# Moving the layer normalisations to ScalarE and a key bias from TensorE to VectorE in a two-layer gated cross-attention kernel

### What is the reference?

```python
# x: (32, 256, 256), ctx_1024: (32, 77, 256), 16 heads of 16
x = x + tanh(g_xattn[0]) * L0_xattn(layernorm(x), ctx_1024)   # softmax(q k / 4) v, then Wo
x = x + tanh(g_ffn[0])   * L0_ffn(layernorm(x))               # fft, product, ifft: one 256x256 matrix, plus bias
x = x + tanh(g_xattn[1]) * L1_xattn(layernorm(x), ctx_1024)   # softmax(q k + bias[h, t, s]) v, then wo
x = x + tanh(g_ffn[1])   * L1_ffn(layernorm(x))               # 8 experts, top 2 of sigmoid gates, square(relu())
# layernorm(x) = (x - mean) / sqrt(var + 1e-5) over the last axis
# bias[h, t, s] = rel_bias[bucket(s - t), h], the same for every image
```

### What was edited?

The normalisation `(x - mean) * rstd` becomes `x * rstd + (-mean * rstd)` on ScalarE. For it VectorE negates the mean in `stats`, and GpSimd makes the product `shift_x` behind each root. The key bias is no longer a matmul: `key_bias` is now a VectorE stage, two adds per image of the float32 bias to two PSUM banks each, between `less_max` and `exp` of layer 1. `bias_hi` and `bias_lo` fall away and `bias_f` gets a buffer of its own. `xr` becomes one buffer per image, and the wait of `norm` on the other image's `weigh` goes. The three stage orders are new for every engine.

```diff
# GpSimd, rstd
                 pool.tensor_tensor(rstd[u][:], var[u][:], half_power[:], ALU.pow).then_inc(sem(f"rstd_ready{u}"), 1)
+                pool.wait_ge(sem(f"rstd_ready{u}"), num(t, 6, 2 * s - 1))
+                pool.tensor_tensor(shift_x[u][:], mv[u][:, :, 0], rstd[u][:], ALU.mult).then_inc(sem(f"rstd_ready{u}"), 1)
# ScalarE, norm (norm_start alike)
+            def norm(t, s, u):
+                act.wait_ge(sem(f"rstd_ready{u}"), num(t, 6, 2 * s))
+                rows, to = (x_end[u], xr[u]) if s == 3 else (x[u], xn[u])
+                for c in range(NC):
+                    last = act.activation(to[:, c], rows[:, c], ACT.Identity, bias=shift_x[u][:, c:c + 1], scale=rstd[u][:, c:c + 1])
+                last.then_inc(sem(f"xn_ready{u}"), 1)
# ScalarE, exp
-                act.wait_ge(sem(f"sc_done{u}"), num(t, 2, l + 1))
+                if l == 0:
+                    act.wait_ge(sem(f"sc_done{u}"), num(t, 2, l + 1))
+                else:
+                    act.wait_ge(sem(f"biased{u}"), num(t, 2, n + 1))
# VectorE, stats
+                dve.tensor_scalar(mean[:, :, 0], mean[:, :, 0], -1.0, None, ALU.mult)
# VectorE, norm (norm_start alike)
-            def norm(t, s, u):
-                dve.wait_ge(sem(f"rstd_ready{u}"), num(t, 3, s))
-                if s == 3:
-                    wait(dve, f"routed_ready{1 - u}", num(t, 2, 2 * u))
-                for c in range(NC):
-                    last = dve.tensor_scalar(to[:, c], rows[:, c], mv[u][:, c, 0:1], rstd[u][:, c:c + 1], ALU.subtract, ALU.mult)
# VectorE, key_bias
+            def key_bias(t, u, n):
+                dve.wait_ge(sem(f"sc_done{u}"), num(t, 2, 2))
+                half = sc[:, 2 * n:2 * n + 2].rearrange("p j n -> p (j n)")
+                dve.tensor_tensor(half, half, bias_f[:, 2 * n:2 * n + 2].rearrange("p j g t -> p (j g t)"), ALU.add).then_inc(sem(f"biased{u}"), 1)
# TensorE, key_bias and by_key
-            def key_bias(t, u):
-                clear("scores")
-                for j in range(NJ):
-                    for b_ in (bias_hi, bias_lo):
-                        pe.matmul(sc[:, j], ident_r[:], b_[:, j].rearrange("p g t -> p (g t)"), start=b_ is bias_hi, stop=False)
-                if l == 0:
-                    clear("scores")
+                clear("scores")
-                            pe.matmul(sc[:, j, g * T:(g + 1) * T], k_, q_, start=l == 0 and g == 0 and n == 0, stop=False)
+                            pe.matmul(sc[:, j, g * T:(g + 1) * T], k_, q_, start=g == 0 and n == 0, stop=False)
# the new order of one pass, around the second layer of image 0
+            run("by_key", t, 0, 1)
+            run("less_max", t, 0, 1)
+            run("stats", t, 1, 1)
+            run("key_bias", t, 0, 0)
+            run("by_key_rest", t, 0, 1)
+            run("norm", t, 1, 1)
+            run("key_bias", t, 0, 1)
+            run("turn", t, "t1", 1)
+            run("turned", t, "t1", 1)
+            run("bias_x", t, 1, 1)
+            run("exp", t, 0, 1, 0)
+            run("exp", t, 0, 1, 1)
+            run("rows_by", t, 1, 1)
+            run("add_x", t, 1, 1)
+            run("keys", n, 0)
+            run("keys_hi", n, 0)
+            run("sums", t, 0, 1, 0, 0)
```

More of the change, by code:

```diff
@@ L189, in build @@
         before_f = sb1("before_f", [P, P])
+        sb1("above", [P, NJ * G * T - NC * D - 32])
         w = sb1("w", [P, 9, NK, D])
+        xr1 = sb1("xr1", [P, NC, D])
+        shift_x = [sb1(f"shift_x{u}", [P, NC]) for u in range(2)]
+        shift_x0 = [sb1(f"shift_x0{u}", [P, NC]) for u in range(2)]
         x_end = [sb1(f"x_end{u}", [P, NC, D]) for u in range(2)]
@@ L304, in first_pass @@
         def first_pass(run, n):
-            run("keys_hi", n, 0)
-            run("keys", n, 0)
-            run("values", n, 0)
[L309 to L313, removed]
+            run("load_x", n, 0)
+            run("tables", n)
+            run("loads", n)
+            run("load_x", n, 1)
+            run("stats", n, 0, 0)
+            run("rstd", n, 0, 0)
@@ new lines, in first_pass @@
+            run("norm_start", n, 0)
+            run("turn_start", n, 0)
+            run("stats", n, 0, 1)
+            run("turned_start", n, 0)
+            run("rstd", n, 0, 1)
+            run("keys", n, 0)
+            run("bias_x", n, 0, 0)
+            run("keys_hi", n, 0)
+            run("keys_lo", n, 0)
+            run("bias_x", n, 0, 1)
+            run("queries", n, 0, 0)
+            run("queries_hi", n, 0, 0, 0)
+            run("queries_hi", n, 0, 0, 1)
+            run("keys", n, 1)
@@ L314, in first_pass @@
+            run("spread", n, 0, 0)
+            run("queries_lo", n, 0, 0, 0)
+            run("queries_lo", n, 0, 0, 1)
+            run("keys_hi", n, 1)
+            run("spread_rest", n, 0, 0)
+            run("norm_start", n, 1)
+            run("keys_lo", n, 1)
+            run("spread", n, 0, 1)
+            run("values", n, 0)
+            run("value_rows", n, 0)
+            run("turn_start", n, 1)
             run("by_query", n, 0, 0, 0)
-            run("keys_lo", n, 0)
+            run("spread_rest", n, 0, 1)
@@ L334, in first_pass @@
+            run("queries_lo", n, 1, 0, 1)
+            run("sums", n, 0, 0, 1, 1)
             run("by_query", n, 1, 0, 1)
-            run("sums", n, 0, 0, 1, 1)
-            run("turned_start", n, 0)
+            run("divide", n, 0, 0, 1)
             run("turn", n, "a0", 0)
+            run("maxima", n, 1, 0, 1)
             run("rows_by", n, 0, 0)
+            run("add_x", n, 0, 0)
+            run("by_key", n, 1, 0)
             run("turn_max", n, 1, 0)
+            run("stats", n, 1, 0)
+            run("less_max", n, 1, 0)
@@ L353, in first_pass @@
             run("bias_x", n, 1, 0)
[L354 to L362, removed]
             run("rows_by", n, 1, 0)
+            run("add_x", n, 1, 0)
             run("sums", n, 1, 0, 0, 0)
+            run("stats", n, 2, 0)
@@ L388, in first_pass @@
             run("turned", n, "a0", 0)
             run("max_turned", n, 1, 0)
+            run("norm", n, 1, 0)
+            run("exp_rest", n, 1, 0)
             run("turned", n, "t1", 0)
@@ L428, in one_pass @@
             run("sums", t, 0, 1, 0, 0)
+            run("stats", t, 2, 1)
+            run("exp_rest", t, 0, 1)
+            run("keys_lo", n, 0)
+            run("rstd", t, 2, 1)
             run("sums", t, 0, 1, 0, 1)
+            run("norm", t, 2, 1)
+            run("divide", t, 0, 1, 0)
             run("sums", t, 0, 1, 1, 0)
+            run("spread", n, 0, 0)
             run("turn", t, "t2", 1)
+            run("spread_rest", n, 0, 0)
+            run("stats", n, 0, 0)
+            run("turned", t, "t2", 1)
@@ L447, in one_pass @@
[L447 to L460, removed]
@@ L469, in one_pass @@
             run("turn_max", t, 1, 1)
-            run("key_bias", t, 1)
+            run("max_turned", t, 1, 1)
+            run("stats", t, 3, 0)
             run("by_key", t, 1, 1)
+            run("value_rows", n, 0)
             run("less_max", t, 1, 1)
-            run("queries", n, 0, 0)
-            run("by_key_rest", t, 1, 1)
+            run("rstd", t, 3, 0)
+            run("values_out", n, 0)
+            run("store_x", t, 0)
+            run("norm", t, 3, 0)
+            run("key_bias", t, 1, 0)
@@ L475, in one_pass @@
+            run("by_key_rest", t, 1, 1)
+            run("turn", t, "t3", 0)
+            run("exp", t, 1, 1, 0)
+            run("key_bias", t, 1, 1)
+            run("exp", t, 1, 1, 1)
+            run("queries", n, 0, 0)
+            run("stats", n, 0, 1)
+            run("queries_hi", n, 0, 0, 0)
+            run("exp_rest", t, 1, 1)
+            run("sums", t, 1, 1, 0, 0)
+            run("rstd", n, 0, 1)
+            run("turned", t, "t3", 0)
             run("by_query", n, 0, 0, 0)
-            run("sums", t, 1, 1, 0, 0)
+            run("queries_hi", n, 0, 0, 1)
@@ L482, in one_pass @@
             run("gate", t, 0)
             run("turn_max", n, 0, 0)
+            run("queries_lo", n, 0, 0, 1)
             run("turn", t, "a1", 1)
[L485 to L493, removed]
-            run("queries", n, 1, 0)
@@ L566, in one_pass @@
-            run("best_two", t, 1)
-            run("add_x", n, 0, 0)
-            run("stats", n, 1, 0)
-            run("norm", n, 1, 0)
-            run("columns", t, 1)
-            run("count_rows", t, 1)
-            run("queries_hi", t, 1, 1, 1)
-            run("turned", t, "a1", 0)
-            run("turned_start", n, 0)
-            run("max_turned", t, 1, 1)
-            run("exp", t, 1, 1, 0)
-            run("sums", n, 1, 0, 0, 1)
-            run("queries_hi", n, 0, 0, 0)
-            run("exp", t, 1, 1, 1)
@@ L585, in one_pass @@
             run("turned", t, "a1", 1)
+            run("by_key", n, 0, 0)
+            run("choose", t, 0)
+            run("best_two", t, 0)
+            run("less_max", n, 0, 0)
+            run("columns", t, 0)
+            run("exp", n, 0, 0, 0)
+            run("keys", n, 1)
```

(157 more changed lines are left out.)

448 lines of the change are left out of this document (141 added, 307 removed).

### What did one profiled run look like?

One profiled execution on the slowest core, in us unless ns is written; L12 is line 12 of the kernel. 1 busy time (PEld: TensorE's weight loads), 2 busy tenths in 40 slices (PEclk: granted clock), 3 DMA queues, 4 the chain that ended last, 5 costly groups with the idle time before them and its releaser, 6 DMA issues.

```text
span 1812.8 us, 42025 instructions
## 1 busy us (share of the span) xinstructions
PE 1651.2 (91%) x13982; PEld 1461.1 (81%) x13983; DVE 1089.7 (60%) x2839; ACT 755.8 (42%) x1323; POOL 733.4 (40%) x1001
## 2 busy tenths in 40 slices
PE   5798999989899998989999898998839999999996
PEld 3687878778787877878787787877729999999996
DVE  2455666565666656566665656665586666666663
ACT  1332333333333333333333333333256777777674
POOL 3134333342433334243333424333244555455454
PEclk9999999989999998999999899999969999999999
DMA  3311101110110111011011101104064555555553
GB/s 118 76 29 30 39 18 39 27 45 18 42 39 17 39 27 45 17 43 39 17 39 27 45 15 44 39 17 128 18 184 74 87 87 84 84 87 84 84 87 47
DMA packets 173692, 96.45 MB, mean 53 GB/s; under 512 B 103008, under 2 KB 167392, under 8 KB 173664
## 3 DMA queue, kind: packets, MB, share of 16 engines
q1 hardware_dynamic: 147072, 60.62, 13.7%
q0 software_dynamic: 26592, 35.47, 11.8%
HBM read 44.51 MB, written 46.50 MB: 50 GB/s over the span
## 4 chain that ended last, share of the span: by engine, by line
PE 58%; issue 18%; POOL 13%; DVE 5%; ACT 3%; DMA 1%; SPq 0%; POOLq 0%; DVEq 0%; ACTq 0%
PE bank L1576 24%; PE scores L1576 11%; POOL sorted_rows L1109 4%; PE bank L1766 4%; PE scores L1766 3%; PE bank L1632 3%; PE scores L1723 3%; POOL rstd L1048 2%; POOL x L1057 2%; PE scores L1710 2%; PE bank L1816 2%; ACT routed L1224 1%; PE scores L1748 1%; DVE xn L1359 1%; PE scores L1691 1%
## 5 line engine op out<-in xcount | busy, mean ns | idle before, releaser
L1128 POOL DMA_INDIRECT out<-y,ids x142 | 222.9, 1569 | 235.3 <-ACT y L1260 155.3
L1186 ACT ACTIVATE turned_x<-bank 128x512 f32<-128x512 f32 x160 | 95.6, 597 | 371.3 <-PE bank L1632 371.3
L1387 DVE TENSOR_REDUCE mx<-scores 128x16 f32<-128x1232 f32 x128 | 183.6, 1434 | 74.5 <-PE scores L1691 66.5
L1576 PE MATMUL bank<-w,turned_x 128*128 128x256 f32 x768 | 201.4, 408 | 11.2 <-ACT turned_x L1186 10.4
L1547 DVE SCALAR_TENSOR_TENSOR h<-scores,relu 128x512 f32<-128x512 f32 x142 | 98.1, 691 | 163.2 <-ACT relu L1253 160.2
L1048 POOL TENSOR_TENSOR rstd<-var,half_power 128x2 f32<-128x2 f32 x96 | 67.8, 706 | 314.5 <-DVE var L1343 314.2
L1109 POOL DMA_INDIRECT sorted_rows<-routed,place x128 | 132.5, 1035 | 109.8 <-ACT routed L1224 43.7
L1576 PEld LDWEIGHTS bank<-w,turned_x 128*128 128x128 f32 x768 | 146.2, 200 | 35.1 <-ACT turned_x L1186 12.6
L1576 PE MATMUL scores<-xt_hi,own_hi 128*128 128x256 f32 x568 | 162.3, 286 | 7.2 <-DVE xt_lo L1534 7.2
L1576 PE MATMUL bank<-down_hi,ht_hi 128*128 x568 | 166.3, 293 | 1.0 <-ACT y L1260 1.0
L1576 PE MATMUL scores<-xt_hi,own_lo 128*128 128x256 f32 x568 | 162.0, 285 | 0.0
(11 more groups left out here) (215 smaller groups left out, 4094.6 us busy)
## 6 DMA issues: line engine op xcount, KB each, us to landing
xe<-sorted_rows SPq DMA_DIRECT2D x71, 257.0 KB
x_new<-x_rows SPq DMA_DIRECT2D x32, 256.0 KB, 2.7
out<-x_end SPq DMA_DIRECT2D x32, 256.0 KB
raw<-w_up_t SPq DMA_DIRECT2D x8, 512.0 KB, 6.3
raw<-w_down_t SPq DMA_DIRECT2D x8, 512.0 KB, 5.7
ctx<-ctx_t SPq DMA_DIRECT2D x32, 77.0 KB
vb<-v_rows SPq DMA_DIRECT2D x64, 38.5 KB
sorted_rows<-zero_rows SPq DMA_DIRECT2D x9, 257.0 KB, 5.7
```

Source lines behind the costliest of these rows:

```text
L1128: pool.indirect_dma_start(out=acc, out_offset=bass.IndirectOffsetOnAxis(ap=ids[j % RING][:, b:b + 1], axis=0), in_=y[j % RING][:, b], in_o ...
L1186: act.activation(turned_x[u][:].rearrange("p k t -> p (k t)"), bankA[:], ACT.Copy).then_inc(sem(f"t_ready{u}"), 1)
L1387: dve.tensor_reduce(mx[u][:, g, :, 0:2 * NC], sc[:, 0:NJ, 0:NC * PK].rearrange("p j (h s) -> p j h s", s=S), AX.X, ALU.max).then_inc(sem(f ...
L1576: last = pe.matmul(dst, w_, m, start=n == 0, stop=n == len(pairs) - 1)
```

### How fast was the old version?

| | before |
|---|---|
| measured, median | 1817.71 us |
| profiled execution, span | 1812.8 us |
| PE busy | 1651.2 us (91%) |
| DVE busy | 1089.7 us (60%) |
| ACT busy | 755.8 us (42%) |
| POOL busy | 733.4 us (40%) |
| PE waits between 100 and 1250 us, as far as the list of waits shows them | 69.0 us |

### Faster or slower?

The kernel now needs 1.3% more time.

The changed kernel takes 1839.53 us (median of 4 runs, 1836.26 to 1845.4) against 1816.4 us of the kernel before (the median of 4 now, with one execution at 1815.09 us added to the three of 1817.71): a ratio of 1.0131, 95% interval 1.0104 to 1.0159. It is slower by 23 us where 50 us less were forecast.

A forecast was written before the change was run, and what follows sets the result against it. The prediction took TensorE to bound the kernel where the change acts. Its terms, -61 us for the key-bias matmuls, +16 for longer norm chains and -5 for orders and buffer, summed to -50, so 1768 us, range 1735 to 1802.

The forecast's parts named there:

- The first step: Part 1: TensorE bounds the kernel, so removing the eight key-bias matmuls of every image frees 32 x 1.92 = 61 us.
- The third step: Norm chains: about 1.2 us longer each; image 1's first chain seems too long to hide, costing 16 us.
- The fourth step: New orders and second row buffer: may give back 5 us of idle time in part 1 and the change-over.
- The way to the other side that was named: Longer norm chains and late bias each stall TensorE: 83 us lost against 61 won, about 1840 us; chance of slower 0.06.

### Why was the prediction wrong?

The prediction was 1768 us, and the kernel took 1839.5. The cause of the measured outcome in short: taking the key bias off TensorE gained 4 us and not 61, because most of that work had filled waits; the move of the normalisations to ScalarE cost 21 us, the main cause of the loss, and the new orders cost 9.

1. The first step said that TensorE bounds the kernel, so that the key-bias matmuls free their 61 us. This step failed, and it is why the forecast gain didn't come. TensorE was busy for 93% of the loop, but its instructions run in a fixed order in which it keeps waiting for chains through the other engines, and the bias matmuls needed nothing from them but a free bank: they ran while something else was awaited. Leaving them out of the old kernel with nothing in their place made it 30 us slower (1844.3 against 1814.1 us), and leaving them out by way of the adds made it 10 us slower (1824.3). In the new orders the move gained 4 us with the normalisations on VectorE (1823.4 to 1819.0) and 13 us with them on ScalarE (1852.2 to 1839.5), not 61. Over passes whose clock stays at 1.00 it gained 1.3 and 1.7 us of the 3.8 us a pass (78.5 to 77.2, and 80.2 to 78.5). With the normalisations on ScalarE and the matmuls there, TensorE waited 1.4 us between 200 and 1250 us for the masked keys (`kr_lo`) of GpSimd, and 22.7 us without the matmuls. Of the 3.8 us a pass left out of the old kernel, an estimated 0.8 and at most 1.5 us were on the path. A busy share of 93% tells that an engine has little slack, and not that any 1.9 us of its work is on the path.

2. The granted clock had no term in the sum. Most kernels without the bias matmuls spent longer at 1.2 GHz: the three kernels with them had mean clocks of 0.974 to 0.978, the seven without 0.947 to 0.975. In the old kernel without the bias matmuls the clock between 145 and 1305 us was 0.94 instead of 0.98, and nearly every pass grew to 81.9 us. In the changed kernel the mean clock of a run is 0.959 against 0.974, which is 0.015 x 2 x 1839 = 55 us more at half speed, worth up to 28 us. The two profiled executions show that it cost less: fourteen passes are 16 us longer than fourteen undisturbed ones both before (1112.0 against 14 x 78.27) and after (1114.9 against 14 x 78.47). So against the kernel before the clock explains little of the 23 us; it counts between the variants. The Trainium skill says of it (TensorE: Matmul & The Clock Gate, "What's actually happening"): "the default state is throttled, and activity releases the throttle." The trace agrees in so far as eight matmuls that take 1.99 us took 3.76 us after waits of 0.60 and 1.09 us; but waits of the same lengths left the clock at 1.00 in undisturbed passes of the kernel before.

3. The third step had each normalisation chain about 1.2 us longer, at a cost of 16 us. The mechanism was right, and the cost too small. From the start of the residual add to the end of the normalisation it was 3.62 us before (651.63 to 655.25) and 4.33 after (664.75 to 669.08), 0.71 us more. One of the four such chains of a pass, the first of image 1, takes 5.4 us, but 5.2 with the normalisation on VectorE too: there GpSimd's root stands behind its scatter issues and masks. The forecast put its 1 us a pass on that chain; in an undisturbed pass of the changed kernel TensorE waits 0.3 us for it, and 2.6 us for all four, 0.5 before. With the normalisations put back on VectorE, the changed kernel takes 1819.0 us: the move costs 20.6 us, the largest single part of the measured loss and its main cause (in that kernel the times scatter from 1801 to 1828 us). With the bias on TensorE the same move costs 28.8 us (1823.4 to 1852.2). With only the negation and the product kept, and the normalisation itself on VectorE, an undisturbed pass is already as long as in the changed kernel (78.5 us, 77.2 without the two). VectorE ended 23 us lighter (1089.7 to 1066.5), which no run shows to have gained anything. The pair of activations takes 1.09 us where VectorE took 0.73. The Trainium skill (Trainium Architecture — The Big Picture, "The five engines, in one table") puts VectorE at up to about 3 times ScalarE per element in simple arithmetic; the trace has 1.5, within that bound.

4. The fourth step had the new orders and the second buffer give back 5 us. They cost: 8.7 us with the old arithmetic (1814.7 to 1823.4). In the traces of the changed kernel the loss is at the ends, 12.0 us up to the first rank matmul and 8.6 us from the last passes to part 2, where TensorE waits 20.5 us for the last weights (12.6 before). The late start is the new orders': the first rank matmul comes at 130.8 us before, at 131.8 with only the bias moved, and at 148.6 with only the orders changed. Putting the context loads ahead of the tables again removed a wait of 12.5 us and brought one of 10.6 us for the values of image 1. Loading the last raw weight earlier shortened the last wait to 15.0 us and the change-over from 113.0 to 105.1, but in that kernel the clock fell in every pass, and it took 1843.9 us.

5. The way to the other side that was named, 1840 us by longer chains and a late bias, gave the measured time. Its first half is what happened. Its second isn't in the new orders: without the adds the changed kernel takes 1844.1 us, no less. (In the old orders, with the adds, TensorE waited 27 us between 200 and 1250 us for what exp writes.) That the time fits is luck in part: it counted 5.2 us of new waits a pass, where an undisturbed pass has about 3 (5 before, 8 after), and 20.6 of the 24 us between the traces stand at the ends.

So the account, in medians: the orders and the buffer +8.7, the key bias -4.4 (where -61 was forecast), the normalisations +20.6, together 1814.7 to 1839.5 us. The parts depend on the order in which they are taken: with the normalisations moved first, they cost 28.8 us and the key bias gains 12.7. The kernel with the normalisations on ScalarE in the old orders was not run.

What stays open: why the clock falls in some passes of one kernel and in none of another whose waits look alike. So the 17 us between the changed kernel and its twin with the product kept but the normalisation on VectorE, at an equal undisturbed pass, are put beside the clocks (0.959 and 0.975) and not proved. That the order of GpSimd's stages makes the wait for the masked keys is read from the trace and not tested.

### What carries over to other kernels?

Before counting an instruction of the busiest engine as gain, look what that engine waits for just behind it: work that needs nothing may be the cover of somebody else's chain, and then its removal becomes waiting, and waiting may cost TensorE its clock. Test it cheaply first, by leaving the work out with nothing in its place: here this made the kernel 30 us slower, and the whole idea could have been dropped. Steps put into a chain that TensorE awaits several times a pass can cost more than a lightened engine off that chain brings: two of 0.19 and 0.20 us made an undisturbed pass 1.3 us longer here, and a VectorE lighter by 23 us showed no gain.

### What did the runs show that was not expected?

- 61 us less work for TensorE made the kernel slower by 30 us, and 61 us more made the changed one slower by only 13 us.
- The undisturbed pass moves by less than the 3.8 us a pass of TensorE work that come or go: 78.3 us before, and 77.2 to 80.2 us over six variants. The kernel with the shortest (77.2, normalisations on VectorE, bias on VectorE, new orders) was granted a mean clock of 0.957 in its timed runs, and took 1818.97 us; the old arithmetic in the new orders (78.5) had 0.978 and took 1823.42.
- The same kernel, with the normalisations and the bias on VectorE in the new orders, took from 1801.2 us at a clock of 0.967 to 1828.5 at 0.955.
- VectorE's tiny add of the epsilon took 0.16 us alone and 0.74 us where GpSimd's own instructions overlapped it (658.05 us in the trace of the changed kernel, 666.74 for the short one).
